# Numerators moved out by the scalar engine and multiplied on the pool engine; the spread's quarters between the query products

### Which function is being tuned?

```python
def _L0_attn_ref(x, Wq, bq, Wk, bk, Wv, bv, Wo, bo, proj):
    ...
    qf = softmax_kernel(q, proj, is_query=True)
    kf = softmax_kernel(k, proj, is_query=False)
    k_sum = jnp.sum(kf, axis=-2)
    d_inv = 1.0 / jnp.einsum('bhnm,bhm->bhn', qf, k_sum)
    context = jnp.einsum('bhnm,bhnd->bhmd', kf, v)
    out = jnp.einsum('bhnm,bhmd,bhn->bhnd', qf, context, d_inv)
    ...
def _L0_ffn_ref(hidden_states, Wq, Wk, Wv, Wo, Ws1, bs1, Ws2, bs2):
    ...
    out_g = jnp.einsum('bkd,de->bke', ctx.transpose(0, 2, 1, 3).reshape(b, K, d), Wo)
    pos = top_idx[:, :, None] * GS + jnp.arange(GS)
    vals = jnp.broadcast_to(out_g[:, :, None, :], (b, K, GS, d))
    out = jnp.zeros((b, s, d), dtype=hidden_states.dtype)
    out = out.at[jnp.arange(b)[:, None, None], pos].set(vals)
    return out
x = _layernorm(x + _L0_attn_ref(...), axis=-1)
x = _layernorm(x + _L0_ffn_ref(...), axis=-1)
```

### What was edited?

For each half `g` of a chunk, the numerators were read from PSUM by DVE, which added the batch's sum and multiplied by the reciprocal denominator (`bnum`); POOL then multiplied by the Newton correction (`bnorm`). Now ACT copies the numerators with the sum added out of PSUM into `nsum` (`bevac`), POOL multiplies by the reciprocal denominator (`bscale`) and then by the correction. The next denominators wait for that copy and for `bcheck` instead of `bnum`. On POOL the second half's two products go ahead of `out_norm` of rows 4 to 7. Quarters 2 and 3 of the spread go from around the output projection to between the two query products on PE, and on DVE behind the two `query` passes; all statistics of the spread (`f6stats`) go ahead of or behind the query passes of the odd step, and their moments (`f6moments`) ahead of the second `bz`. The last chunk keeps the old form.

```diff
+            def bscale(d, g):
+                pl.wait_ge(s["bne"], 2 * d + g + 1)
+                pl.tensor_tensor(nsum[g], nsum[g], rden[g], ALU.mult).then_inc(s["bnm"], 1)
             def bnorm(d, g):
                 pl.wait_ge(s["bru"], 2 * d + g + 1)
-                pl.wait_ge(s["bna"], 2 * d + g + 1)
+                pl.wait_ge(s["bnm"], 2 * d + g + 1)
                 need(pl, "byr", 2 * d)
-                pl.tensor_tensor(oT[:, g, :], nrec[g], rden[g], ALU.mult).then_inc(s["bot"], 1)
+                pl.tensor_tensor(oT[:, g, :], nrec[g], nsum[g], ALU.mult).then_inc(s["bot"], 1)
...
             # POOL, step2
+                if k.b:
+                    bscale(c - 1, 0)
                 if k.f3 is not None:
                     attn_norm(k.f3)
                 if k.b:
                     bnorm(c - 1, 0)
                 if k.a:
                     residual(2 * i + r // 2, r % 2, c)
+                if k.b:
+                    bscale(c - 1, 1)
+                    bnorm(c - 1, 1)
                 if k.ot is not None:
                     out_norm(k.xo, range(4, 8))
-                if k.b:
-                    bnorm(c - 1, 1)
...
+            def bevac(d, g):
+                act.wait_ge(s["bnr"], 2 * d + g + 1)
+                act.activation(nsum[g], bank[:, NB, :], ACT.Identity,
+                               bias=ssum[:, g:g + 1]).then_inc(s["bne"], 1)
...
             # ACT, step2
                     bln(d, 0, k.was_ctx)
                     brec(d, 0)
+                    bevac(d, 0)
...
                     bln(d, 1)
                     brec(d, 1)
+                    bevac(d, 1)
                 if k.p:
                     pl1(c - 2)
...
             # DVE, step2
                     bcheck(d, 0)
-                    bnum(d, 0)
...
                     bcheck(d, 1)
-                    bnum(d, 1)
                 if k.a:
                     bias(c)
+                if k.f6 is not None:
+                    f6stats(k.f6, k.xf, range(0, 4))
                 if k.q:
                     query(k.n, k.npar, 0)
+                if k.f6 is not None:
+                    f6(k.f6, 2, k.xf)
+                if k.q:
                     query(k.n, k.npar, 1)
+                if k.f6 is not None:
+                    f6(k.f6, 3, k.xf)
+                    f6stats(k.f6, k.xf, range(4, 8))
...
                 if k.f6 is not None:
-                    f6(k.f6, 2, k.xf)
-                    f6(k.f6, 3, k.xf)
-                    f6stats(k.f6, k.xf, range(4, 6))
+                    f6moments(k.f6)
                 if k.b:
                     bz(d, 1 - par, 1)
-                if k.f6 is not None:
-                    f6stats(k.f6, k.xf, range(6, 8))
...
                     f2a(k.f1)
-                if k.f3 is not None:
-                    f6stats(k.f3, k.xf, range(0, 4))
...
             # PE, numden
-                need(pe, "bna", 2 * c + g)
+                need(pe, "brt", 2 * c + g)
+                need(pe, "bne", 2 * c + g)
...
             # PE, f6
-                if n in (1, 3):
-                    if k.b:
-                        pe.wait_ge(s["bz"], 2 * (k.c - 1) + 1)
-                    elif k.p:
-                        pe.wait_ge(s["pld"], k.c - 1)
-                    if n == 1:
-                        need(pe, "f6z", 4 * b)
-                    else:
-                        pe.wait_ge(s["f6z"], 4 * b + 2)
+                if n == 3:
+                    pe.wait_ge(s["abL"], k.c + 1)
+                elif n == 1:
+                    pe.wait_ge(s["bz"], 2 * (k.c - 1) + 1)
                 elif k.b:
-                    pe.wait_ge(s["bna"], 2 * k.c)
+                    pe.wait_ge(s["brt"], 2 * k.c)
...
             # PE, step2
+                if k.f6 is not None:
+                    f6(k.f6, 2, k)
                 if k.q:
                     query(k.n, k.npar, k.ni, 1)
+                if k.f6 is not None:
+                    f6(k.f6, 3, k)
...
+                if k.f6 is not None:
+                    pe.wait_ge(s["f6z"], 4 * k.f6 + 4)
                 if k.b:
                     y(c - 1, 0, k.a)
                 if k.f3 is not None:
                     f6(k.f3, 0, k)
                 if k.ctx is not None:
                     k1(k.ctx, k.f3)
-                if k.f6 is not None:
-                    f6(k.f6, 2, k)
                 if k.a:
                     pairs(c, par, ci, 0, k.q)
...
                 if k.f3 is not None:
                     f6(k.f3, 1, k)
-                if k.f6 is not None:
-                    f6(k.f6, 3, k)
                 if k.b:
                     y(c - 1, 1, k.a)
```

More of the change, by code:

```diff
@@ L142, in performer_kernel @@
         nrec = [vw[:, EH + g].rearrange("p h d -> p (h d)") for g in range(EH)]
+        nsum = [wvsum[:, 1, :], sb("nsum1", [P, CH])[:]]
         ot, z = ef_rows[1][:, 0:8, :], ef_rows[1][:, 8:12, :]
@@ L172, in performer_kernel @@
             kcp kcs kcd k1r k1d k2d css cst csd csr csa
-            bdd be bnr bln brc brt bru bna bot byr bz bst bve bve0 brs brs0 bx1 plr pld p2r p2d
+            bdd be bnr bln brc brt bne bnm bru bna bot byr bz bst bve bve0 brs brs0 bx1 plr pld p2r p2d
             f1r f1q f1d f2r f2m f2s f2e f2t f2n f2a f3r f3d f4r f4d f5r f5d f5l f6r f6z f6st f6ve f6ve0 f6rs f6rs0 f6o gsum xt2 halfA halfB""".split()
@@ L389, in ln2, with bnorm_last @@
                 pl.tensor_tensor(nmr2[:], nmean2[:], rstd2[:], ALU.mult).then_inc(s["f6rs"], 1)
+            def bscale(d, g):
+                pl.wait_ge(s["bne"], 2 * d + g + 1)
+                pl.tensor_tensor(nsum[g], nsum[g], rden[g], ALU.mult).then_inc(s["bnm"], 1)
             def bnorm(d, g):
                 pl.wait_ge(s["bru"], 2 * d + g + 1)
-                pl.wait_ge(s["bna"], 2 * d + g + 1)
+                pl.wait_ge(s["bnm"], 2 * d + g + 1)
                 need(pl, "byr", 2 * d)
-                pl.tensor_tensor(oT[:, g, :], nrec[g], rden[g], ALU.mult).then_inc(s["bot"], 1)
+                pl.tensor_tensor(oT[:, g, :], nrec[g], nsum[g], ALU.mult).then_inc(s["bot"], 1)
+            def bnorm_last():
+                pl.wait_ge(s["bru"], 2 * LAST + 1)
+                pl.wait_ge(s["bna"], 1)
+                pl.wait_ge(s["byr"], 2 * LAST)
+                pl.tensor_tensor(oT[:, 0, :], nrec[0], rden[0], ALU.mult).then_inc(s["bot"], 1)
             def context(b):
@@ L450, in _ @@
             run_steps(pl, step2)
-            bnorm(LAST, 0)
+            bnorm_last()
             pl.wait_ge(s["f2n"], B - 1)
@@ L837, in k2 @@
                     dve.wait_ge(s["csa"], 1)
-                need(dve, "bna", 4 * b)
+                need(dve, "bne", 4 * b)
                 dve.tensor_copy(ssum[:], ssall[:, bass.ds(b, 1), :, :].rearrange(
@@ L922, in f6stats, with f6moments @@
                     dve.bn_stats(bst62[:, t, :], buf[:, t, :]).then_inc(s["f6st"], 1)
[L923 to L926, removed]
+            def f6moments(b):
+                dve.wait_ge(s["f6st"], LN2N * b + 8)
+                need(dve, "f6o", 8 * b)
+                moments(bst62, mom2, nmean2, rstd2, "f6st", LN2N * b + 8, "f6ve", b + 1)
             def bz(d, par, n, banks=Y_BANK):
@@ L1033, in _ @@
             dve.wait_ge(s["bru"], 2 * LAST + 2)
-            dve.wait_ge(s["bna"], 2 * LAST + 2)
+            dve.wait_ge(s["bna"], 2)
             dve.wait_ge(s["byr"], 2 * LAST)
@@ L1057, in _ @@
             f6stats(B - 2, X1[0], range(4, 8))
+            f6moments(B - 2)
             f2b(B - 1)
@@ L1547, in _ @@
             spare(3, 0)
-            pe.wait_ge(s["bna"], 2 * LAST + 1)
+            pe.wait_ge(s["bna"], 1)
             pe.wait_ge(s["f5l"], B - 1)
```

### What did one profiled run look like?

How to read it: one execution, slowest core, us unless ns; L and a number is a source line. 1 busy time by engine, 2 the same in 40 slices (tenths; PEclk the granted TensorE clock), 3 DMA queues, 4 the chain that set the end, 5 groups by cost and what they waited for, 6 DMA issues and landing times.

```text
span 1245.7 us, 35226 instructions
## 1 busy us (share of the span) xinstructions
PE 1136.0 (91%) x14064; PEld 823.3 (66%) x14064; DVE 885.8 (71%) x1860; ACT 764.7 (61%) x1240; POOL 408.7 (33%) x437
## 2 busy tenths in 40 slices
PE   8999999999999778999899889989989989998885
PEld 7788888888888655565565556655656655655653
DVE  5677676777777455767877777776787787688675
ACT  5776767767777336665665665665566565566441
POOL 3112121212112022234444344345255255344322
PEclk9999999999999989999999999999999999999997
DMA  7433334243433223123132322322321421420112
GB/s 279 139 118 128 124 112 140 101 152 101 140 113 132 92 88 115 59 69 127 69 98 93 107 91 95 109 91 66 138 91 62 142 91 57 147 91 23 47 35 67
DMA packets 59149, 128.85 MB, mean 103 GB/s; under 512 B 4112, under 2 KB 45584, under 8 KB 50912
## 3 DMA queue, kind: packets, MB, share of 16 engines
q1 hardware_dynamic: 58176, 125.27, 30.0%
q0 software_dynamic: 784, 2.43, 0.6%
q10 hardware_dynamic: 144, 0.52, 0.1%
HBM read 73.68 MB, written 54.53 MB: 103 GB/s over the span
## 4 chain that ended last, share of the span: by engine, by line
PE 64%; DVE 21%; POOL 5%; issue 4%; DMA 3%; ACT 1%; SPq 0%; DVEq 0%; ACTq 0%; POOLq 0%
PE bank L1092 11%; PE bank L1317 8%; PE bank L1081 7%; DVE stab L846 6%; PE bank L1082 6%; PE bank L1083 6%; PE bank L1303 6%; PE bank L1168 5%; DVE bst L941 3%; PE bank L1285 3%; PE bank L1352 2%; DVE bst L922 2%; DVE vw L883 2%; DVE vw L877 2%; POOL ef L414 2%
## 5 line engine op out<-in xcount | busy, mean ns | idle before, releaser
L1092 PE MATMUL bank<-pbH,kq 64*128 64x256 f32 x2048 | 233.2, 300 | 39.2 <-DVE stab L846 33.0
L1092 PEld LDWEIGHTS bank<-pbH,kq 64*128 64x128 f32 x2048 | 173.1, 188 | 112.0 <-DVE stab L846 68.2
L598 ACT ACTIVATE e<-bank 128x1024 f32<-128x1024 f32 x128 | 124.1, 1021 | 130.4 <-PE bank L1289 130.4
L519 ACT ACTIVATE ef<-bank,negc 128x1024 f32<-128x1024 f32 x128 | 142.6, 1115 | 72.9 <-DVE negc L736 71.9
L846 DVE TENSOR_REDUCE stab<-bank 128x16 f32<-128x1024 f32 x128 | 153.2, 1215 | 26.1 <-PE bank L1092 26.0
L736 DVE TENSOR_REDUCE negc<-bank 128x1 f32<-128x1024 f32 x128 | 150.8, 1219 | 3.6 <-PE bank L1092 2.3
L1092 PE MATMUL bank<-pbN,kq 64*128 64x256 f32 x1024 | 145.6, 281 | 0.0
L1317 PE MATMUL bank<-wos,oT 128*128 128x256 f32 x496 | 120.6, 387 | 2.6 <-POOL oT L395 2.6
L395 POOL TENSOR_TENSOR oT<-vw 128x512 f32<-128x512 f32 x63 | 80.9, 1284 | 104.4 <-DVE vw L883 54.7
L799 DVE SCALAR_TENSOR_TENSOR kq<-bank,colsb,kq 128x512 fp32r<-128x512 f32 x64 | 48.1, 751 | 87.5 <-ACT kq L551 87.5
L364 POOL COPY xsum<-xsp 128x2 f32 (+1 forms) x31 | 5.7, 185 | 307.8 <-ACT xHL L491 307.8
(11 more groups left out here) (196 smaller groups left out, 2662.3 us busy)
## 6 DMA issues: line engine op xcount, KB each, us to landing
xsplit<-xHL SPq DMA_DIRECT2D x32, 1024.0 KB, 4.8
xHL<-xsplit SPq DMA_DIRECT2D x32, 1024.0 KB, 4.9
xs<-in_x SPq DMA_DIRECT2D x32, 512.0 KB, 6.0
xs<-in_xt SPq DMA_DIRECT2D x31, 512.0 KB, 5.6
out<-ef SPq DMA_DIRECT2D x15, 1024.0 KB, 9.2
bias_rows<-bhl SPq DMA_DIRECT2D x32, 128.0 KB, 1.7
bst<-bias_rows SPq DMA_DIRECT2D x128, 16.0 KB
out<-ef SPq DMA_DIRECT2D x2, 512.0 KB, 3.0
```

What stands on the lines that cost most here:

```text
L519: act.activation(ef[par][:, t, :].rearrange("p (g e f) -> p e g f", g=EH, e=2), bank[:, b:b + 2, :].rearrange("p e (g f) -> p e g f", g=EH ...
L598: act.activation(e2[g][:, 2 * jj:2 * jj + 2, :], bank[:, 2 * jj:2 * jj + 2, :], ACT.Exp).then_inc(s["be"], 1)
L1092: last = pe.matmul(bank[:, b + e, cols_], k_[h_, g, rows_], p_[h_, :], start=n == 0, stop=n == 2)
```

### How long did it take before?

| what | value |
|---|---|
| time, median of 3 runs | 1249.06 us (1242.39 to 1250.2) |
| profiled execution: its own time | 1247.49 us |
| profiled execution: span of the trace | 1245.7 us |
| PE busy | 1136.0 us (91%) |
| DVE busy | 885.8 us (71%) |
| ACT busy | 764.7 us (61%) |
| POOL busy | 408.7 us (33%) |
| mean granted TensorE clock | 0.981 |
| chain that ended last, by engine | PE 64%, DVE 21%, POOL 5%, issue 4%, DMA 3% |

### What was expected?

TensorE, waiting for VectorE, was taken to bind the second phase. Per step, 0.7 us (statistics) plus 0.6 (numerators) less 0.55 (ScalarE) gave 0.75, over 30 steps 22 us: 1249 - 22 = 1227 us, range 1209 to 1247.

### Faster or slower?

Run time went down by 3.0%.

| | before | changed |
|---|---|---|
| time, median (lowest to highest) | 1246.19 us (1242.39 to 1250.2), 4 runs | 1210.71 us (1209.72 to 1211.34), 4 runs |
| span of the profiled execution | 1245.7 us | 1209.5 us |
| PE, DVE, ACT, POOL busy, us | 1136.0, 885.8, 764.7, 408.7 | 1126.5, 843.9, 791.4, 486.7 |
| mean granted TensorE clock | 0.981 | 0.989 |

The ratio is 0.9695, with a 95% interval of 0.9656 to 0.9735: faster by 3%, where 1.8% was forecast.

A forecast was written before the change was run, and what follows sets the result against it.

The forecast's parts named there:

- What binds the kernel: Second phase, 31 steps of about 24.5 us: TensorE waits for VectorE's row maxima (33.0 us) and numerators (16.4 us).
- 0.7 us a step from the statistics: VectorE, ahead of the first row maximum: moving the spread's statistics away was to save 0.7 us a step.
- 0.6 us a step from the numerators: VectorE, between row maximum and next denominator product: taking out the 0.76 us numerator pass was to save 0.6 us a step.
- 0.55 that ScalarE gives back: Two added ScalarE evictions, 0.685 us each, delay the pooled rows' copy-out, which gates the bias product: 0.55 us a step lost.
- 30 steps and nothing else: The whole gain was counted as net 0.75 us over 30 steps, 22 us.
- The rival, GpSimd's second product ahead of the output projection, 1267 us: One 1.28 us GpSimd product delays the output projection in all 31 steps, 40 us; held unlikely, slower by over 1% 0.10.

### Why was the prediction right in direction and too small?

The main cause of the 3% is that TensorE waits less for VectorE, and the larger part of that is that the statistics of the spread no longer stand on VectorE between the last residual sum and the first row maximum. With the spread's half of the change alone (quarters and statistics moved, the numerators left on VectorE) the kernel took 1222.63 us, a ratio of 0.9812 to the kernel before where the whole change has 0.9695. With four statistics passes, 1.41 us, put back into that stretch of the changed kernel it rose from 1210.71 to 1226.02 us, a ratio of 0.9832, and TensorE's wait for the maxima from 18.8 to 31.4 us, against 33.0 before the change. These 15.3 us are under half of the 35.5; the rest is the numerators, TensorE's clock and the end of the kernel.

Point by point:

- **What binds the kernel.** The forecast said that TensorE waits for VectorE's maxima (33.0 us) and numerators (16.4 us). Right: both waits fell, to 18.8 and 0.0 us, in the changed kernel. (Its step of about 24.5 us was read too long, as a step in the loop took 23.69 us on average; its sum does not use that.)
- **0.7 us a step from the statistics.** Too much: with the spread's half alone a step in the loop went from 23.69 to 23.17 us on average, 0.52.
- **0.6 us a step from the numerators, less 0.55 that ScalarE gives back.** This is the step that failed. It left 0.05 us; on top of the spread's half the numerators brought 0.43 us a step (23.17 to 22.74). The give-back was the wrong term, 0.55 us where the added wait was 0.18, and 0.43 with 0.18 makes the 0.6 of the other term: the wait of the bias product (of `sq` and `nhones`) grew from 15.8 to 21.4 us in 31 steps, 0.18 each, and with the second eviction moved behind the copy the kernel took 1209.34 us, 1.4 less, which is within the scatter of the executions. The forecast put the two evictions of a step ahead of ScalarE's copy of the pooled rows, which ended 0.31 us before the bias product that waits for it, and did not ask whether ScalarE had idle time ahead of that copy. It had: 20.7 us behind POOL's output rows fell to 0.7, and 27.7 us behind the denominators to 12.2. The first of these goes only when the statistics move, because POOL's rows wait for VectorE's moments: with the spread's half alone POOL's wait for them fell from 77.6 to 16.9 us and ScalarE's for the rows to 8.5. With the numerators' half alone (ScalarE's evictions and GpSimd's products, the spread as before) they stayed at 77.5 and 20.6 us, ScalarE held the bias product for 27.3 us, a step in the loop fell by 0.07 us only, and the kernel took 1241.47 us. So the two halves help each other, and pricing each on the old schedule misses that.
- **30 steps and nothing else.** Here the sum failed too, by a term put at nothing. The end, from the last query pass of the loop on, fell by 9.0 us, from 90.7 to 81.7. TensorE's 466 products there took 69.0 us at a mean clock of 0.87 before and 62.9 us at 0.96 after, so most of it goes with the clock; the last output projection's 16 products alone took 5.38 us before and 3.69 us after. It came with the spread's half, with which alone the end took 82.1 us. Two runs of the kernel before put products that nobody reads into TensorE's waits. Where they filled the waits of the loop's steps alone, the end stayed at 90.7 us; where they filled those of the last step too, it took 87.4 us, and the clock no longer dropped to 1.2 GHz in that step. Which of the moved pieces keeps the clock up in the rest of the end was not isolated.
- **The clock in the steps.** Not priced either: three steps of 26.25 us and not 24.6 in the profiled execution, 5.0 us. With products in the wait no step of the profiled execution fell, but the time moved only to 0.9976 of the kernel before (0.994 to 1.0012). Executions of the kernel before lay from 1240.19 us at a mean clock of 0.986 to 1253.24 us at 0.975, so the part of the gain that is clock differs from one execution to the next. An estimate of its average: a straight line through the 32 executions of the kernel before that ran beside these experiments falls by 1.2 us for each 0.001 of mean clock, and drawn on from their mean of 0.980 to the changed kernel's 0.989 it gives about 10 us of the 35.5, steps and end together.
- **The rival, GpSimd's second product ahead of the output projection, 1267 us.** It did not come: that projection's wait for POOL went from 2.6 us to 0.0. The products took 1.28 to 1.29 us each, and the normalised output of rows 4 to 7 stood behind them.

In sum: 0.95 us a step in the loop where 0.75 was forecast, 25.2 us over the 30 steps (the first ones gain less), 5.0 of low clock in the steps, 9.0 in the end, 3.0 lost in the entry: 36.2 us of span, where 22 were forecast. Of what went wrong, the give-back (0.37 us a step too much, some 11 us), the end (9.0) and the clock (5.0) made the forecast too small; the statistics (0.18 us a step too much, some 5 us) and the entry (3.0), which the change does not touch, hid part of that by luck.

The Trainium skill, "TensorE: Matmul & The Clock Gate", Part 1, has it that the default state is throttled and activity releases the throttle. This case agrees: eight denominator products took 1.93 us at 1.2 GHz and 1.06 us at 2.4 GHz, and with the waits filled with products the steps of the profiled execution stayed at the higher level. The Trainium skill's "GPSIMD Engine Reference", section 4.1, puts a two-input elementwise operation at about twice VectorE's time on GpSimd. It does here: in the kernel before the same multiply took 1284 ns on POOL and, in the one place where VectorE does it, 693 ns there. The added products did not hold TensorE up, as the output projection's wait for POOL was 0.0 us.

### What carries over to other kernels?

Ask what stands on an engine between the last input it gets and the first output that the bottleneck waits for, and move that out first, even if it is short. Before charging an added operation to a chain, look for idle time on that engine ahead of it, and ask whether another part of the same change removes what caused that idle time. Price the end of the kernel and the low-clock stretches as terms of their own: a forecast from the loop alone left out 14 of 36 us here.

### What did the runs show of the hardware?

TensorE's clock fell in the kernel before after several short waits, none over 1.41 us just ahead of the first fall, and not after one long one. It did so in single steps of a loop whose other steps look alike: in three of 30, eight steps apart, and with the numerators moved alone in none, though that kernel's wait for the maxima was the same (32.9 us). These counts are of one profiled execution each; over all executions the mean granted clock was 0.980 in the kernel before, 0.985 with the numerators moved alone and 0.984 with products in the waits. POOL's two products per step, 78 us more of POOL's time, did not slow VectorE's row maxima, which took 1215 ns before and 1218 ns after.
